# Four small operations of each turn from VectorE to ScalarE, and two branch sums in one operation

### What is the reference?

```python
gx = x.reshape(bg, cg, h, w)                         # cg = 32, h = w = 32
x_h, x_w = mean(gx, axis=3), mean(gx, axis=2)        # rows, columns
hw = w_hw @ concat([x_h, x_w]) + b_hw
gate = gx * sigmoid(x_h) * sigmoid(x_w)              # after the 1x1 conv above
x1 = (gate - mu) * rsqrt(var + EPS) * gn_w + gn_b    # mu, var over the pixels
br1 = prelu(conv3x3(gx, w_b1) + b_b1, a_b1) + gx
br2 = prelu(conv3x3_dilated2(gx, w_b2) + b_b2, a_b2) + gx
x2 = w_cat @ concat([br1, br2]) + b_cat
x11 = softmax(mean(x1, axis=(2, 3)))
x21 = softmax(mean(x2, axis=(2, 3)))
weights = einsum('gc,gchw->ghw', x11, x2) + einsum('gc,gchw->ghw', x21, x1)
out = gx * sigmoid(weights)[:, None]
```

### Which lines change?

The gate's input, x21 and c, and the copy of kappa become `Identity` activations on ScalarE, with their own places in its order of stages; they leave VectorE's order. The two branch sums, one instruction for each column, become one `tensor_tensor` over both columns, and TensorE waits for one count of `y` for each instance.

```diff
--- before.py
+++ after.py
@@ -521,6 +521,15 @@
                 a.activation(dst[:, 0, :, 0:W], img(x_of(n)[:]), ACT.Identity, bias=sm("nmr", n),
                              scale=sm("rs", n, 2)[:, 0:1]).then_inc(sem("h"), 1)
 
+            def gate_input(n):
+
+                need(act, "negm", n)
+                need(act, "rows", n)
+                need(act, "xs", n)
+                need(act, "hw", n - 4)
+                a.activation(hwin[n.n % 4][:], xs[n.n % 4][:], ACT.Identity, bias=sm("negm", n),
+                             scale=1.0 / W).then_inc(sem("hwin"), 1)
+
             def gates(n):
 
                 need(act, "hw", n)
@@ -559,6 +568,20 @@
                 a.activation(sm("e", n), lrep[n.n % 4][:, 0:1], ACT.Exp, bias=sm("negmax", n)).then_inc(sem("exp"), 1)
                 a.activation(eall[n.n % 4][:], lall[n.n % 4][:], ACT.Exp, bias=sm("negmax", n),
                              accum_out=sm("esum", n)).then_inc(sem("esum"), 1)
+
+            def constant_terms(n):
+
+                need(act, "rsum", n)
+                a.activation(sm("x21", n), sm("e", n), ACT.Identity, scale=sm("rsum", n)).then_inc(sem("x21"), 1)
+                need(act, "shift", n)
+                need(act, "x21", n)
+                a.activation(sm("c", n), sm("x21", n), ACT.Identity, bias=col("k0", n.layer),
+                             scale=sm("shift", n)).then_inc(sem("c"), 1)
+
+            def kappa(n):
+
+                need(act, "kappa", n)
+                a.activation(sm("kap", n), sps[:, KAPPA], ACT.Identity).then_inc(sem("kap"), 1)
 
             def tanh_weights(n, parts=None):
                 need(act, "kap", n)
@@ -577,14 +600,16 @@
                         act.wait_ge(sem("xnew"), count)
                         a.activation(y[:, at], y[:, at], ACT.Identity, bias=mt[:, n.tile:n.tile + 1], scale=0.5 / GX).then_inc(sem("fin"), 1)
 
-            run_steps([(square_x, 0), (high, 0), (square_x, 1), (high, 1), (softmax_gn_b, 0), (scale_cat, 0), (gates, 0),
-                       (slope1, 0), (square_x, 2), (square_gate, 0), (slope2, 0), (high, 2), (exponent, 0), (gates, 1),
-                       (square_x, 3), (slope1, 1), (tanh_weights, 0)],
+            run_steps([(square_x, 0), (high, 0), (square_x, 1), (high, 1), (softmax_gn_b, 0), (scale_cat, 0), (gate_input, 0),
+                       (gates, 0), (slope1, 0), (square_x, 2), (square_gate, 0), (slope2, 0), (gate_input, 1), (high, 2),
+                       (exponent, 0), (gates, 1), (constant_terms, 0), (square_x, 3), (slope1, 1), (gate_input, 2),
+                       (kappa, 0), (tanh_weights, 0)],
                       [(slope2, -1), (square_gate, 0), (gates, 1), (square_x, 2), (exponent, -1),
-                       (slope1, 0), (high, 2), (tanh_weights, -1), (final, -1)],
-                      [(slope2, -1), (square_gate, 0), (exponent, -1), (slope1, 0), (tanh_weights, -1),
-                       (half(slope2, 0), 0), (half(slope2, 1), 0), (final, -1),
-                       (exponent, 0), (half(tanh_weights, 0), 0),
+                       (slope1, 0), (constant_terms, -1), (high, 2), (kappa, -1), (tanh_weights, -1), (gate_input, 2),
+                       (final, -1)],
+                      [(slope2, -1), (square_gate, 0), (exponent, -1), (slope1, 0), (constant_terms, -1), (kappa, -1),
+                       (tanh_weights, -1), (half(slope2, 0), 0), (half(slope2, 1), 0), (final, -1),
+                       (exponent, 0), (constant_terms, 0), (kappa, 0), (half(tanh_weights, 0), 0),
                        (half(tanh_weights, 1), 0), (half(final, 0), 0), (half(final, 1), 0)])
 
         @block.vector
@@ -724,15 +749,6 @@
                 v.tensor_reduce(xs[n.n % 4][:, H:2 * H], x_of(n)[:].rearrange("p (h w) -> p w h", w=W), AX.X,
                                 ALU.add).then_inc(sem("xs"), 1)
 
-            def gate_input(n):
-
-                need(dve, "negm", n)
-                need(dve, "rows", n)
-                need(dve, "xs", n)
-                need(dve, "hw", n - 4)
-                v.tensor_scalar(hwin[n.n % 4][:], xs[n.n % 4][:], 1.0 / W, sm("negm", n),
-                                ALU.mult, ALU.add).then_inc(sem("hwin"), 1)
-
             def pivot(n):
 
                 need_sums(dve, n)
@@ -799,9 +815,7 @@
                 need(dve, "gs", n)
                 need(dve, "pre1", n)
                 need(dve, "pre2", n)
-                for k in range(2):
-                    v.tensor_scalar(sm("y", n, 2)[:, k:k + 1], sm("psum", n, 3)[:, k:k + 1], sm("gs", n, 2)[:, k:k + 1],
-                                    None, ALU.add).then_inc(sem("y"), 1)
+                v.tensor_tensor(sm("y", n, 2), sm("psum", n, 3)[:, 0:2], sm("gs", n, 2), ALU.add).then_inc(sem("y"), 1)
 
             def gate_rows(n):
 
@@ -831,15 +845,6 @@
                 v.tensor_scalar(sm("u", n), sm("rsum", n), sm("rwv", n), sm("e", n), ALU.mult,
                                 ALU.mult).then_inc(sem("u"), 1)
 
-            def constant_terms(n):
-
-                need(dve, "rsum", n)
-                v.tensor_scalar(sm("x21", n), sm("e", n), sm("rsum", n), None, ALU.mult).then_inc(sem("x21"), 1)
-                need(dve, "shift", n)
-                need(dve, "x21", n)
-                v.tensor_scalar(sm("c", n), sm("x21", n), sm("shift", n), col("k0", n.layer),
-                                ALU.mult, ALU.add).then_inc(sem("c"), 1)
-
             def gate_weights(n):
 
                 need(dve, "u", n)
@@ -861,11 +866,6 @@
                 need(dve, "w", n - 1)
                 v.scalar_tensor_tensor(wsum[:], gate[n.parity][:], sm("u", n), pre[1][:], ALU.mult,
                                        ALU.add).then_inc(sem("wsum"), 1)
-
-            def kappa(n):
-
-                need(dve, "kappa", n)
-                v.tensor_copy(sm("kap", n), sps[:, KAPPA]).then_inc(sem("kap"), 1)
 
             def update(n, parts=None):
 
@@ -883,19 +883,19 @@
             run_steps([(row_sums, 0), (pivot, 0), (moments, 0), (largest_conv(0), 0), (variance, 0), (largest_conv(1), 0),
                        (row_sums, 1), (pivot, 1), (low, 0), (moments, 1), (setup_scales, 0), (variance, 1),
                        (setup_weights, 0), (setup_vectors, 0), (largest_cat, 0), (setup_shares, 0),
-                       (column_sums, 0), (gate_input, 0), (row_sums, 2), (setup_bases, 0), (mean, 2), (prelu1, 0),
-                       (gate_rows, 0), (setup_low_blocks, 0), (column_sums, 1), (gate_input, 1), (variance, 2),
+                       (column_sums, 0), (row_sums, 2), (setup_bases, 0), (mean, 2), (prelu1, 0),
+                       (gate_rows, 0), (setup_low_blocks, 0), (column_sums, 1), (variance, 2),
                        (prelu2, 0), (branch_sums, 0), (sum_second, 0), (logits, 0), (row_sums, 3), (softmax, 0),
-                       (sum_gate, 0), (constant_terms, 0), (mean, 3), (column_sums, 2), (gate_input, 2), (prelu1, 1),
-                       (kappa, 0)],
+                       (sum_gate, 0), (mean, 3), (column_sums, 2), (prelu1, 1),
+                       ],
                       [(gate_rows, 0), (prelu2, -1), (branch_sums, -1), (mean, 2), (sum_second, -1), (logits, -1),
-                       (row_sums, 2), (variance, 2), (softmax, -1), (sum_gate, -1), (constant_terms, -1), (prelu1, 0),
-                       (kappa, -1), (column_sums, 2), (gate_input, 2), (update, -1)],
+                       (row_sums, 2), (variance, 2), (softmax, -1), (sum_gate, -1), (prelu1, 0),
+                       (column_sums, 2), (update, -1)],
                       [(gate_rows, 0), (prelu2, -1), (branch_sums, -1), (sum_second, -1), (logits, -1),
-                       (softmax, -1), (sum_gate, -1), (constant_terms, -1), (prelu1, 0), (kappa, -1), (update, -1),
+                       (softmax, -1), (sum_gate, -1), (prelu1, 0), (update, -1),
                        (half(prelu2, 0), 0), (branch_sums, 0), (half(prelu2, 1), 0), (half(sum_second, 0), 0),
                        (logits, 0), (half(sum_second, 1), 0), (softmax, 0), (gate_weights, 0),
-                       (constant_terms, 0), (kappa, 0), (half(update, 0), 0), (half(update, 1), 0)])
+                       (half(update, 0), 0), (half(update, 1), 0)])
 
         @block.tensor
         def _(pe):
@@ -964,7 +964,7 @@
 
             def mean_x2(n):
 
-                need(pe, "y", n, 2)
+                need(pe, "y", n)
                 need(pe, "kap", n - 1)
                 need(pe, "thw", n if n.n == 0 else n + 2 if (n + 2).live else n + 1 if (n + 1).live else n)
                 if n.n == 0:
```

### Where does the old version spend its time?

One profiled execution on the slowest core, in us unless ns is written; L12 is line 12 of the kernel. 1 busy time (PEld: TensorE's weight loads), 2 busy tenths in 40 slices (PEclk: granted clock), 3 DMA queues, 4 the chain that ended last, 5 costly groups with the idle time before them and its releaser, 6 DMA issues.

```text
span 161.2 us, 3904 instructions; the slowest of 8 cores (159.3 to 161.2 us)
## 1 busy us (share of the span) xinstructions
PE 134.2 (83%) x1462; PEld 70.6 (44%) x1462; DVE 116.2 (72%) x264; ACT 74.2 (46%) x117; POOL 95.3 (59%) x173
## 2 busy tenths in 40 slices
PE   0239999999998292999999979999996998699870
PEld 0239994486434140534543443444443343334420
DVE  0676997588999551486899979889987746675741
ACT  4350711554256233453673566467355428124533
POOL 7550940969962995678269959968995940600000
PEclk9999999999999759569999999999999999779998
DMA  4995987862189409941994398289549843000203
GB/s 134 248 303 159 216 186 180 197 152 53 29 199 219 98 17 216 217 98 27 215 222 87 80 217 188 65 201 225 112 95 217 202 167 126 10 0 0 111 19 130
DMA packets 12130, 22.71 MB, mean 141 GB/s; under 512 B 2256, under 2 KB 4560, under 8 KB 12112
## 3 DMA queue, kind: packets, MB, share of 16 engines
q1 hardware_dynamic: 12112, 22.47, 57.1%
HBM read 2.96 MB, written 2.10 MB: 31 GB/s over the span
## 4 chain that ended last, share of the span: by engine, by line
PE 30%; DVE 28%; POOL 14%; issue 11%; ACT 8%; DMA 5%; SPq 1%; DVEq 0%; ACTq 0%; POOLq 0%
PE zps L950 13%; DVE pre L788 7%; PE wps L1039 6%; ACT slope L547 5%; DMA xin<-x_in 5%; DVE wsum L862 4%; DVE pre L853 4%; PE wps L1028 4%; POOL gate L420 3%; POOL hl L398 3%; DVE xin L880 3%; DVE xs L716 3%; DVE xs L724 2%; PE zps L909 2%; POOL gx L386 2%
## 5 line engine op out<-in xcount | busy, mean ns | idle before, releaser
L950 PE MATMUL zps<-rep,whi 128*32 128x512 f16 (+1 forms) x768 | 67.5, 401 | 3.5 <-issue 3.5
L950 PE MATMUL zps<-rep,wlo 128*32 128x512 f16 (+1 forms) x384 | 39.4, 399 | 0.0
L950 PEld LDWEIGHTS zps<-rep,whi 128*32 128x32 f16 (+1 forms) x768 | 21.0, 98 | 32.7 <-issue 14.8
L788 DVE SCALAR_TENSOR_TENSOR pre<-zps,bias,slope 128x1024 f32<-128x1024 f32 (+1 forms) x17 | 20.7, 1217 | 8.2 <-ACT slope L547 8.2
L547 ACT ACTIVATE slope<-zps,slope_b,par 128x1024 f32<-128x1024 f32 (+1 forms) x17 | 19.5, 1148 | 9.8 <-PE zps L950 9.7
L420 POOL TENSOR_TENSOR gate<-gx,colp 128x1024 f32<-128x1024 f32 x8 | 18.9, 2366 | 2.0 <-DVE pre L853 1.3
L398 POOL TENSOR_TENSOR hl<-gx,hl 128x1024 f16<-128x1024 f32 x7 | 14.4, 2059 | 1.4 <-ACT hl L521 0.8
L568 ACT ACTIVATE wps<-wps,small,half_tanh 128x1024 f32<-128x1024 f32 x7 | 8.2, 1177 | 14.5 <-PE wps L1039 12.7
L538 ACT ACTIVATE junk<-gate,small 128x1024 bf16<-128x1024 f32 x8 | 9.2, 1147 | 10.7 <-POOL small L425 10.6
L950 PEld LDWEIGHTS zps<-rep,wlo 128*32 128x32 f16 (+1 forms) x384 | 10.5, 98 | 7.9 <-issue 0.8
L1039 PE MATMUL wps<-wsum,v_blk 128*128 128x512 f32 x28 | 13.7, 613 | 0.0
(11 more groups left out here) (155 smaller groups left out, 231.2 us busy)
## 6 DMA issues: line engine op xcount, KB each, us to landing
rep<-hl SPq DMA_DIRECT2D x64, 136.0 KB, 2.9
rep<-hl SPq DMA_DIRECT2D x32, 131.8 KB, 2.5
rep<-hl SPq DMA_DIRECT2D x32, 127.5 KB, 3.2
xin<-x_in SPq DMA_DIRECT2D x3, 512.0 KB, 8.5
out<-xin SPq DMA_DIRECT2D x3, 512.0 KB, 2.6
xin<-x_in SPq DMA_DIRECT2D x2, 256.0 KB, 3.3
w_cat<-cat_in SPq DMA_DIRECT2D x1, 512.0 KB, 9.5
out<-xin SPq DMA_DIRECT2D x2, 256.0 KB, 2.1
```

The source lines that it names most:

```text
L788: v.scalar_tensor_tensor(pre[k][:, at], zps[k][:, at], col("bias", n.layer, k), slope[k][:, at], ALU.add, ALU.max, accum_out=sums[:, i:i + ...
L950: ins = t.matmul(zps[k][g * CG:(g + 1) * CG, half * HALF:(half + 1) * HALF], w[0:used, la, k, d, :], rows, start=(d == 0 and p == 0), stop ...
```

### How long did it take before?

| what | value |
|---|---|
| time of two runs | 163.16 and 167.62 us (median 165.39) |
| the profiled execution: its own time | 163.21 us |
| its span on the slowest core | 161.2 us (cores 159.3 to 161.2) |
| TensorE (PE) matmuls busy | 134.2 us, 83% |
| VectorE (DVE) busy | 116.2 us, 72%, 264 instructions |
| ScalarE (ACT) busy | 74.2 us, 46%, 117 instructions |
| GpSimd (POOL) busy | 95.3 us, 59% |
| chain that ended last | PE 30%, DVE 28%, POOL 14%, issue 11%, ACT 8% |
| granted TensorE clock, 50 to 78 us | 0.76; 1.00 from 78 to 134 us |

### Faster or slower?

New time over old: 0.9895, so faster.

The changed kernel took 161.57 us in the median against 163.16 us for the kernel before, both measured again in turn. The ratio is 0.9895, with a 95% interval of 0.9867 to 0.9922: some 1.7 us faster. The ratio leaves out the executions in which the cores of one die ran longer at a lower granted clock, so it is not quite the quotient of the two medians. The profiled execution took 161.55 us, with a span of 159.4 us on the slowest core.

The account below looks back on a forecast made before the run. TensorE bounds the steady turns when its inputs are ready; other turns lose time to a chain through VectorE, ScalarE and GpSimd. Gains of 1.0, 0.9, 0.6 and 0.4 us less 0.5 us take 163.2 us to 160.8 us (158.6 to 163.4).

Parts of the forecast that it names:

- The setup: In the setup, x21, c and the gate input hold up prelu1 and the next gate; taking them off VectorE gives 1.0 us.
- c ready behind `wsum` and the kappa matmul behind c: In the turn ending with the weights at 129 us, both run on ScalarE under the 1.8 us of wsum: 0.9 us.
- The slope behind the final scaling: In the turn before the weights at 129 us, VectorE reaches the update sooner, winning 0.6 of 0.93 us of ScalarE's slope.
- The merged sums: The two branch sums as one operation save 0.1 us in perhaps four turns: 0.4 us.
- The deduction for the GpSimd loop: Taken off the gains for the GpSimd loop that also holds the tanh of the gates: 0.5 us, an estimate.
- The way to the other side: In-order ScalarE waits before high, tanh or the next slope, 0.5 us in seven turns, ending near 164.3 us; no separate chance.

### Why the prediction of 160.8 us held, and which of its terms did not

Predicted were 160.8 us (158.6 to 163.4), 2.4 us less than the 163.2 of the profiled execution. Measured were 161.57 us and a ratio of 0.9895, which is 1.7 us. Direction and range held; the parts of the sum did not come out as listed. Three of its four gains measured less than half of what they were given (0.27, 0.37 and 0.17 us for 1.0, 0.9 and 0.6), and 0.92 us of the measured 1.7 came from two things in the last full turn that it did not list. That the total came out within 1 us was in part luck.

**The main cause of the 1.7 us** is that x21 and c left VectorE's order in the last two full turns: 0.57 us in the last and 0.38 us in the one before, together 0.95 of the 1.72 us that the mean core gained in the profiled executions. On VectorE c was ready some 0.5 us after `wsum`, and in the last full turn TensorE waited up to 1.33 us for it; on ScalarE it is made while VectorE forms `wsum`, and the wait is 0.79 us. From ScalarE's slope of the second branch of instance 6, over prelu2, branch sums, logits, softmax and `wsum`, to the kappa matmul, it took 8.25 us before and 7.17 us after; the stretch between the slopes of instances 6 and 7 shrank from 12.62 to 11.56 us on the average of the cores, 1.06 us. The runs divide it in three, by the cores that kept their clock:

- 0.35 us: an idle time of VectorE in front of the branch sums, whose cause stays open (last section). With the gate's input alone on ScalarE it was gone and the stretch took 12.27 us.
- 0.57 us: the place of c. With x21, c and kappa on ScalarE too, and the branch sums still two instructions, the stretch took 11.70 us.
- 0.14 us: the merged branch sums, from 11.70 to 11.56 us, and again from 12.27 to 12.13 us where they alone were changed.

I had put no gain of c in this turn at all. In the turn before, x21, c and kappa alone on ScalarE gave the 0.38 us of the whole change (14.07 against 14.45 us). In the last turn they gave only 0.18 us alone, because the granted clock fell there on all eight cores. As whole kernels, the one with x21, c and kappa alone on ScalarE was 0.6% faster, the one with the sums merged alone 0.6%, and with the gate's input alone the time did not change (ratio 1.0011).

**The setup, predicted 1.0 us, gave 0.27 us at most.** The prediction took 0.14, 0.27 and 0.48 us for x21, c and the gate's input out of the chain of waits, with handoffs. The step that failed took these small operations of VectorE in the chain for the thing that held prelu1. They did stand in the chain, but ScalarE's slope, which prelu1 also needs, started at 45.49 us before, behind a square of x, and at 45.51 us after. Removing work from one of two inputs that come almost together only exposes the other: prelu1 came 0.22 us sooner on all cores, and the next two tanh of the gates 0.27 us. How much of this reached the end, the varying clock in the stretch behind hides; the next slope of the second branch came only 0.06 us sooner. A chain of waits names the one that came last and is silent on how near the next one was.

**c ready behind `wsum` and the kappa matmul behind c, in the turn that ends with the weights near 129 us, predicted 0.9 us, gave 0.37 us for the whole turn.** The price of c and of the kappa matmul was read right, but TensorE's wait for c was only 0.30 us there (0.29 to 0.31 us on all cores): it was busy with convolutions until then, and the kappa matmul of 0.31 us still comes in its order. What a delay costs is the wait that it causes at the reader, and the list of TensorE's waits showed 0.5 us in all for this line on that core.

**The slope behind the final scaling, predicted 0.6 us, gave 0.17 us.** In the turn before, in which ScalarE's slope stood behind the final scaling, the slope still starts right behind the scaling (scaling from 118.58 us, slope from 119.64 us; before, 119.29 and 120.34 us). Both moved together with the turn, whose length went from 14.69 to 14.52 us only: VectorE's earlier update did not part them. The gate's input alone on ScalarE gave the same 0.16 us (14.53 us), x21, c and kappa alone nothing (14.68 us).

**The merged sums, predicted 0.1 us in each of four turns, gave that:** 0.07, 0.07, 0.14 and 0.14 us of their own in the four turns from instance 2 to 3 and from 4 to 7, when they alone were merged. They also gave something the prediction did not name. (Alone they shortened the last turn by 0.49 us, but 0.35 us of it are the idle time that any of the changes to VectorE's instructions removed.) In the changed kernel with the two sums taken apart again the time rose to 163.88 us, a ratio of 1.0068 to the kernel before. TensorE's wait for the tanh of the gates in the turn before the last grew from 1.20 to 1.48 us on all cores; on six of eight the granted clock fell behind it, and these took 15.95 us for that turn, the two others 14.36 us. On the core read it was 0.76 in the mean of 7 us, and 0.50, that is 1.2 instead of 2.4 GHz, for some 3 us of them:

```profile
124.00:125.00 1.00, 1.00 (x18) 0.57 (x22) 0.90 (x4) 0.00 (x0) 0.90 (x2) 0.94 0.95 222
125.00:126.00 1.00, 1.00 (x12) 0.17 (x4) 0.33 (x2) 0.60 (x3) 1.00 (x1) 0.50 0.93 224
...
129.00:130.00 1.00, 1.00 (x21) 0.31 (x12) 0.13 (x2) 0.00 (x0) 0.70 (x4) 1.00 0.57 122
```

These are windows of 1 us: busy us (count) of PE, PEld, DVE, ACT and POOL, then the granted clock. The Trainium skill, "TensorE: Matmul & The Clock Gate", in its part on the clock gate, says that a monitor of TensorE's activity sets its clock to one of two rates; these windows agree, at 0.50 and 1.00 with mixtures only at the edges. The parts of the change are therefore not additive: alone the three gave -0.6% (merged sums), -0.6% (x21, c and kappa) and +0.1% (the gate's input), but the last two together, without the merged sums, gave +0.7%.

**That the drop of the clock in the last turn of the kernel before costs time** was my first theory after the result, and it was wrong. With filler matmuls in that wait the clock stayed at 1.00 on all cores, and the kernel took 162.94 us against 162.97 us: ScalarE's next slope started 0.49 us sooner, and then TensorE waited for c, 1.02 us. The same drop costs 1.6 us in the turn before, where TensorE's pace sets the end, and 0.6 us in the last turn of the changed kernel with its sums undone, where c comes early enough.

**The deduction for the GpSimd loop, estimated at 0.5 us, named a wait that is there; its size is not shown.** In the middle turns the change won 0.24 us between instances 2 and 3 and lost 0.25 us between 3 and 4: TensorE's wait for the tanh of the gates grew from 1.12 to 1.41 us. The chain in front of that tanh runs through GpSimd's operations, from 83.9 to 93.4 us in the changed kernel without a step of VectorE. In the timeline of GpSimd of the kernel before, the mean of the gate comes last, behind the small operations of `totals`:

```profile
91.24 1.30 POOL L441 TENSOR_SCALAR small<-small,par 128x1 f32<-128x1 f32 x1
92.65 0.26 POOL L446 TENSOR_SCALAR small<-small 128x1 f32<-128x1 f32 x1
92.99 0.19 POOL L449 TENSOR_TENSOR small<-small 128x1 f32<-128x1 f32 x1
93.16 0.31 POOL L456 TENSOR_SCALAR mt<-keep,small 128x1 f32<-128x1 f32 x1
93.44 0.19 POOL L458 TENSOR_SCALAR small<-small 128x1 f32<-128x1 f32 x1
93.59 0.20 POOL L465 TENSOR_TENSOR small<-scale,small 128x2 f32<-128x2 f32 x1
93.74 0.19 POOL L425 TENSOR_TENSOR small<-small,nums 128x1 f32<-128x1 f32 x1
```

With the mean (L425) moved in front of `totals` (from L446) in the changed kernel, and nothing else changed, the time fell to 158.56 us; the turn between instances 3 and 4 went from 14.70 to 13.47 us, and there TensorE was busy 13.87 us of the 14 between 92 and 106 us (core 3), where it had been 12.59:

```profile
92.00:106.00 14.00, 13.87 (x174) 6.66 (x170) 12.44 (x21) 9.63 (x17) 12.76 (x19) 1.00 0.69 159
```

So the middle turns were held by a wait that ends with GpSimd's small operations, which the change had left where they were. How much of the change's own gain this wait took back is known only for these two turns, 0.25 us.

**The way to the other side that the prediction named,** ScalarE held up in its order by the new operations, is real but small: in the last turn TensorE waits 0.79 us for c behind a slope of ScalarE, still less than it waited before. The gate's input may have a part in the wait of 1.48 us of the turn before: that wait was 1.36 us with x21, c and kappa alone on ScalarE, and with the gate's input alone 1.48 us on five cores and 1.22 us on three. What in ScalarE's order does this was not tried.

### What carries over to other kernels?

Before pricing work that leaves a busy engine, look for each place at the reader: how long does it wait for this input, and when do its other inputs arrive? Here VectorE gave up 7.5 us, and the kernel kept 1.7 of it, 1.4 in the two turns where TensorE really waited for VectorE. When the steady turns are held by a loop over a third engine, the order of small instructions on that engine is worth more than its busy time tells (here the mean core gained 3.8 us by one instruction of 0.19 us in another place), and parts of a change should be tried inside the whole too, since two kernels whose waits in one turn differed by 0.28 us lost the clock behind it on none and on six of eight cores.

### What was not expected of the hardware?

- How often the clock fell behind a wait of TensorE, in the profiled executions from 90 us on: behind waits of up to 1.43 us for the tanh of the gates or the branch sums, on no core of any kernel. Behind 1.48 us for the tanh in the turn before the last, on six of eight cores with the sums undone, at a cost of 1.6 us, and on one of five with the gate's input alone. Behind 1.50 us for the branch sums in the last turn, on all eight cores with x21, c and kappa alone on ScalarE, on five with the gate's input alone, and on two with the sums undone, the two that had kept it a turn earlier. Behind 1.85 us, on six of eight cores of the kernel before. So the length of the wait does not decide it alone; what else does stays open.
- VectorE's branch sums of instance 6 started 0.49 us after prelu2's last result on all eight cores of the kernel before and of the run with filler matmuls, and 0.14 us after it on all eight cores of every other kernel, whatever had been changed on VectorE. The chain calls 0.40 us of it "issue", a wait for nothing that the profile shows. These 0.35 us are a third of what the last turn gained, and no instruction's duration accounts for them. Its cause stays open; it was not tried.
- GpSimd's operations on 128x1 take 0.19 us or some 1.2 us, the same line in different turns of the kernel before (L441: 0.34 and 1.30 us). The Trainium skill, "GPSIMD Engine Reference", in its key points, says that GpSimd shares its SBUF interfaces with VectorE and contends with instructions of two SBUF inputs. The slow case read falls beside a large VectorE operation (L441 from 91.24 to 92.54 us, the gate product of VectorE from 91.12 to 92.33 us), which agrees in this one case; no run here took the VectorE operation away.
